# A second attention whose first batch is prepared inside the preceding down product: what it does to a one-core kernel

## The chip, the cores and the metric

The kernel runs on one core of a Trainium2 chip. The metric is the device time of one execution in microseconds (us); the kernel before takes 797.61 us (median of three runs, 797.24 to 797.83). The core has five engines that run their own instruction queues in order and meet only at semaphores: PE (matrix products; PEld is its weight load), DVE (vector), ACT (scalar, activations), POOL (general) and SP (which only issues DMAs here).

## What is computed

The input x is 8 batches of 256 rows by 256 columns, in all 2048 rows, held as 16 tiles of 128 rows. Four layers follow one another, each adding to x:

```
x = x + xattn0(layernorm(x), ctx, ctx)          # attention among the 16 heads of one row
x = x + ffn0(layernorm(x))                      # quantised: gate, up, sigmoid, down
x = x + xattn1(layernorm(x), ctx, ctx, Wq..Wo)  # the second attention: 16 heads, 256 keys per batch
x = x + ffn1(layernorm(x))                      # 8 experts, each row goes to one of them

ffn0(x):  x = qdq(x); up = qdq(x @ up.T); gate = qdq(x @ gate.T)
          gate = qdq(gate * sigmoid16(gate)); o = qdq(gate * up); return o @ down.T
xattn1:   Q = z @ Wq.T + bq;  K = ctx @ Wk.T + bk;  V = ctx @ Wv.T + bv
          softmax(Q K^T / 4) V per head, then @ Wo.T + bo
```

The change sits at the seam between ffn0's down product and xattn1.

## The kernel before, in words

**Buffers.** `arena` is one large buffer of 24576 words per partition. During ffn0 its first half is G (the gate, later the product that goes into the down product) and its second half U (the up side). Later stages lay their own tiles over it. `stackT[par][w]` holds, for even (par 0) and odd (par 1) batches, the turned queries (w = 0) and keys (w = 1) of all 16 heads; before the change all four lie in the first 8192 words, hence inside G. `W1`, the first expert weights (4 MB), are loaded to words 8192 to 16384. PSUM has 8 banks of 512 words; the down product uses banks 6 and 7, and the side steps of the second attention use the same two as `side`.

**The down product** (lines 1056 to 1067 on ACT, 1560 to 1582 on DVE, 2123 to 2136 on PE). It runs over 16 row tiles t. ACT's `product(t)` scales a tile of G (L1060). DVE's `product_int(t)` takes off the rounding constant (L1564). PE's `down(t)` makes 12 matmuls into bank 6 or 7 (L2128). DVE's `residual(t)` adds the result to X (L1568) and takes the tile's statistics (L1571). Two buffers exist of each, so `product_int(t+1)` may be made while `down(t)` runs, but not before `down(t-1)` has ended. On all three engines tiles 2 to 15 are a loop.

**The seam.** Once tile 15 is done, DVE finishes the split of the first batch's keys, computes mean and reciprocal deviation of all 16 tiles (`norm_stats(5)`, L1205 to L1225, with one square root on ACT, L1071) and normalises the first batch (`zs(0)`, L1613). Then the steps of the list `FIRST` run on PE, ACT and DVE: "parts 4" to "parts 7" turn the keys (8 transposes each, L2172, taken out of PSUM by L548, alternately on ACT and DVE), "turn z" turns the normalised rows (4 transposes, L2146; copy on ACT, L1082), "project" makes the queries (8 matmuls, L2162), DVE adds the bias (L1625), ACT and DVE split the queries into three bfloat16 terms (`high_parts` L1097, `rest_parts` L1588, `mid_parts` L1102, `low_parts` L1594), and "parts 0" to "parts 3" turn them. POOL meanwhile waits for the last residual, clears the value buffers (L699, L702), places the first batch's values (`place_values`, L687), adds the key bias of batch 1 (`add_key_bias`, L669) and, once the last side step is out of PSUM, makes the high parts of batch 1's keys (`key_high`, L675).

**The rounds.** `round_` then runs once per batch over 16 heads h. PE's `first_scores` (L2213) of head h waits until the maximum of head h-2 is taken; DVE takes row maxima (`row_max`, L1661), every fourth head they are split and turned (`max_parts`, L1669, L1671; L2249; L1702), PE makes the scores a second time four heads later (L2225, L2227), ACT takes their exponential (L1114), PE weighs the values (L2241). The side steps for the next batch are spread over the round by the table `PLAN`; `zs(v+1)` comes behind head 0. Round 0 belongs to batch 0.

Of the kernel before, what the change touches and what calls it, by code (L numbers as in the profile page):

```python
# [8 lines left out]
BF16 = mybir.dt.bfloat16  # L9
# [7 lines left out]
P = 128  # L17
# [58 lines left out]
def build(nc, A, out):  # L76
# [17 lines left out]
    with es:  # L94
# [3 lines left out]
        def sem(name):  # L98
            return es.enter_context(nc.semaphore(name))
# [216 lines left out]
        def before_on(bank, kind, k):  # L316
# [42 lines left out]
        stackT = [[arena[0:NP6, 2048 * (2 * par + w):2048 * (2 * par + w) + 2048].bitcast(BF16)  # L359
                   .rearrange("p (h n) -> p h n", h=H) for w in range(2)] for par in range(2)]  # L360
# [81 lines left out]
        FIRST = ["parts 4", "parts 5", "parts 6", "parts 7", "turn z", "project", "parts 0", "parts 1", "parts 2", "parts 3"]  # L442
# [46 lines left out]
        W1 = arena[:, 8192:8192 + E * KD * F1].rearrange("p (n f) -> p n f", f=F1)  # L489
# [3 lines left out]
        b2B = arena[:, E * F1:E * F1 + E * D].rearrange("p (e d) -> p e d", e=E)  # L493
# [32 lines left out]
        EZ0 = E * (F1 + D)  # L526
# [25 lines left out]
        def _(pool):  # L552
# [167 lines left out]

            for step in FIRST:
                steps[BANK[step]].next()
# [119 lines left out]
        def _(act):  # L842
# [219 lines left out]

            product(0, 0)
# [29 lines left out]
            def high_parts(h):  # L1093

                act.wait_ge(ev6, steps[0].now())
                act.wait_ge(ev7, steps[1].now())
                act.copy(parts(0, "high")[:, H * h:H * (h + 1)], qkf[:, 0, h].rearrange("p (j d) -> p j d", d=HD)  # L1097
                         .unsqueeze(2).broadcast_to((P, H, 3, HD))).then_inc(high_ready, 1)

            def mid_parts(v):  # L1100
                act.wait_ge(rest_ready, 2 * v + 2)
                act.copy(parts(0, "mid"), rest[:, 0:512].rearrange("p (j d) -> p j d", d=HD)  # L1102
                         .unsqueeze(2).broadcast_to((P, HP * H, 2, HD))).then_inc(mid_ready, 1)

            def deviation(k, a=0, b=T):
                act.wait_ge(var_ready, k)
                act.activation(rstd[:, a:b], var[:, a:b], ACT.Sqrt).then_inc(sd_ready, 1)
# [14 lines left out]
            def round_(v, par, before=True, after=True):  # L1122
                for h in range(H):
                    b, _, hb = lagged(v, par, h, LAG)
                    if h == 4 and before:
                        take_half(v - 1, 1)
                    if h >= LAG or before:
                        exp(b, hb)
                    if not after and h == 2:
                        deviation(6, 0, EARLY)  # L1130
                    for step in planned(h, before, after):
                        side_step(step, v + 1, 1 - par)
                    if after and h in (3, 4):
                        high_parts(h - 3)
                    if after and h == 6:
                        mid_parts(v + 1)
                    if h == 12:
                        take_half(v, 0)

            for step in FIRST:  # L1140
                side_step(step, 0, 0)
                if step == "project":
                    for h in range(HP):
                        high_parts(h)
                    mid_parts(0)
# [16 lines left out]
            deviation(7, EARLY, T)  # L1162
# [35 lines left out]
        def _(dve):  # L1198
# [374 lines left out]
            product_int(0, 0)  # L1573
            product_int(0, 1)
            residual(0, 0)
            with dve.Fori(1, T // 2) as i:
                st.enter(i, 1, 2)
                product_int(i, 0)
                residual(2 * i - 1, 1)
                product_int(i, 1)  # L1580
                residual(2 * i, 0)
                st.leave(T // 2 - 1)
# [14 lines left out]
            rest_parts(0, 1)  # L1597
# [78 lines left out]
            def round_(v, par, half, before=True, after=True):  # L1676
                for h in range(H):
                    row_max(v, h)
                    if after and h == 0:
                        zs(v + 1)  # L1680
                    if not after and h == 2:
                        norm_stats(6, 0, EARLY)
# [31 lines left out]
            zs(0)  # L1714
            for step in FIRST:
                side_step(step, 0, 0)
                if step == "project":
                    rest_parts(0, 0)
                    low_parts(0, 0)
# [17 lines left out]
            norm_stats(7, EARLY, T)  # L1737
# [158 lines left out]
        def _(pe):  # L1896
# [235 lines left out]
            down(0, 0)  # L2132
            down(0, 1)
            with pe.Fori(1, T // 2) as i:
                down(i, 0)
                down(i, 1)
# [134 lines left out]

            for step in FIRST:
# [115 lines left out]
```

## Time and profile before

| | |
|---|---|
| median of 3 runs | 797.61 us |
| the profiled execution: its own time | 793.15 us |
| its span, first to last instruction | 791.1 us, so 2.05 us lie around it |
| PE busy / DVE / ACT / POOL | 637.4 / 530.2 / 417.8 / 210.4 us |
| mean granted clock of PE | 0.918 of full speed |
| the down product, first to last matmul | 337.24 to 381.98 us |
| first scores of the second attention | 406.18 us |

All times of the trace below count from the start of the span. In a row of the timeline or the chain the first number is the start, the second the duration; in brackets stands how long the engine had been idle and what released it.

### The profile page before, as it was taken

Reading aid. Unit: us, or ns where it says so; the run is one execution under the profiler, and the core shown is the slowest. Engines: PE = TensorE matmul, PEld = TensorE weight load, DVE = VectorE, ACT = ScalarE, POOL = GpSimd, SP = SyncE. Lnnn points to the kernel's source line nnn. Section 1 sums busy time; section 2 is a strip of 40 time slices with the busy share of each in tenths; the row PEclk is TensorE's granted clock in tenths of the full one; section 3 lists DMA queues with packets and bytes.
Section 4 is the critical chain, followed back from the end, with each engine's and each line's share of the span. In section 5 each row is a group of like instructions: output and inputs, shape, how many; then the busy total and the mean of one; then the engine's idle time right before and its main releaser. Section 6 shows DMA issues by size and latency. Waiting matters only on the chain.

```text
span 791.1 us, 16285 instructions
## 1 busy us (share of the span) xinstructions
PE 637.4 (81%) x5592; PEld 483.6 (61%) x5593; DVE 530.2 (67%) x1167; ACT 417.8 (53%) x662; POOL 210.4 (27%) x247
## 2 busy tenths in 40 slices
PE   3479879884999958799658988898888785199996
PEld 3367757663444437688546766666666554189995
DVE  8787777677345999645557787787787633635553
ACT  7477867664437989634127655655565441012221
POOL 1362949100002860100220220220120000136662
PEclk9699999997899989989869999999999995579998
DMA  8820000001000010000500000000006221023330
GB/s 229 239 44 2 2 2 2 2 2 54 0 0 0 0 54 0 1 0 0 211 2 2 2 1 2 0 0 0 0 30 209 71 108 62 24 69 102 102 96 22
DMA packets 28566, 34.60 MB, mean 44 GB/s; under 512 B 6034, under 2 KB 23700, under 8 KB 28388
## 3 DMA queue, kind: packets, MB, share of 16 engines
q1 hardware_dynamic: 25572, 25.79, 10.7%
q0 software_dynamic: 2944, 8.13, 3.5%
q8 instruction: 33, 0.54, 0.3%
q14 instruction: 17, 0.14, 0.1%
HBM read 25.72 MB, written 7.47 MB: 42 GB/s over the span
## 4 chain that ended last, share of the span: by engine, by line
PE 56%; DVE 22%; ACT 12%; issue 8%; DMA 0%; POOL 0%; DVEq 0%; ACTq 0%; POOLq 0%
PE PS L2060 6%; PE PS L2327 6%; PE PS L2128 6%; PE PS L2337 5%; PE PS L2241 4%; PE PS L2213 2%; PE PS L2225 2%; PE PS L2172 2%; PE PS L1937 2%; DVE negm L1661 2%; PE PS L2227 2%; PE PS L2187 2%; DVE neg L1313 2%; PE PS L2162 2%; PE PS L2000 2%
## 5 line engine op out<-in xcount | busy, mean ns | idle before, releaser
L1661 DVE TENSOR_REDUCE negm<-PS 128x2 f32<-128x512 f32 x128 | 86.9, 686 | 24.0 <-PE PS L2213 22.8
L2060 PE MATMUL PS<-zT,wspace 128*128 (+1 forms) x192 | 85.6, 609 | 2.8 <-DVE zT L1461 2.8
L2060 PEld LDWEIGHTS PS<-zT,wspace 128*128 128x128 f32 x192 | 37.4, 196 | 49.7 <-issue 41.4
L2225 PE MATMUL PS<-arena 96*128 96x256 bf16 x256 | 64.5, 278 | 2.7 <-ACT sig L1114 1.8
L1114 ACT ACTIVATE pt_more<-PS 128x512 f32<-128x512 f32 x64 | 38.2, 598 | 49.7 <-PE PS L2227 48.1
L2227 PE MATMUL PS<-sig,select_row 96*128 96x256 bf16 x256 | 64.1, 277 | 0.0
L889 ACT ACTIVATE sig<-PS 128x512 f32<-128x512 f32 x64 | 38.4, 600 | 34.9 <-PE PS L1989 34.8
L1313 DVE TENSOR_REDUCE neg<-PS 128x4 f32<-128x512 f32 x64 | 43.9, 686 | 16.6 <-PE PS L1957 16.1
L1465 DVE TENSOR_REDUCE amax<-arena (+1 forms) x48 | 32.7, 681 | 30.2 <-ACT arena L962 30.0
L740 POOL DMA_INDIRECT arena<-rows_zx,row_src x23 | 24.6, 1072 | 106.0 <-DVE row_src L1836 99.3
L2172 PE MATMUL PS<-identb,zT 128*96 128x128 bf16 x512 | 41.6, 228 | 13.3 <-DVE zT L1594 6.8
L2213 PE MATMUL PS<-arena 96*128 96x256 bf16 x256 | 50.0, 278 | 2.1 <-DVE arena L548 1.8
L1176 ACT ACTIVATE wspace<-PS,b1T 128x128 f32<-128x128 f32 x46 | 14.4, 364 | 67.9 <-PE PS L2327 67.9
L2327 PEld LDWEIGHTS PS<-work,arena 128*128 128x128 f32 x368 | 47.8, 204 | 3.1 <-ACT work L1170 2.0
L2327 PE MATMUL PS<-work,arena 128*128 128x128 f32 x368 | 48.5, 288 | 1.2 <-ACT work L1170 1.2
L962 ACT ACTIVATE arena<-PS,qs 128x512 f32 (+1 forms) x48 | 33.4, 696 | 28.5 <-PE PS L2060 26.0
L2172 PEld LDWEIGHTS PS<-identb,zT 128*96 128x96 bf16 x512 | 37.1, 129 | 17.7 <-issue 12.0
L2128 PE MATMUL PS<-wspace,work 128*128 128x256 f32 x192 | 44.7, 398 | 3.9 <-DVE work L1564 3.9
L675 POOL CAST zT<-arena 128x1536 bf16 (+1 forms) x8 | 11.8, 1469 | 131.3 <-DVE arena L548 131.2
L653 POOL TENSOR_SCALAR sig<-sig 128x512 f32<-128x512 f32 x24 | 15.4, 641 | 113.1 <-ACT sig L980 113.1
L2128 PEld LDWEIGHTS PS<-wspace,work 128*128 128x128 f32 x192 | 38.5, 201 | 9.9 <-DVE work L1564 4.1
L1937 PE MATMUL PS<-identb,wspace 128*96 128x128 bf16 x352 | 26.6, 235 | 21.2 <-DVE wspace L1299 11.8
(300 smaller groups left out, 1668.3 us busy)
## 6 DMA issues: line engine op xcount, KB each, us to landing
arena<-in_L_ffn_W_dram SPq DMA_DIRECT2D x2, 4096.0 KB, 13.9
zT<-in_ctx_dram SPq DMA_DIRECT2D x4, 512.0 KB, 9.1
X<-in_x_dram SPq DMA_DIRECT2D x4, 512.0 KB, 9.5
rows_zx<-X SPq DMA_DIRECT2D x4, 512.0 KB, 4.1
rows_zx<-zT SPq DMA_DIRECT2D x4, 512.0 KB, 3.1
arena<-work SPq DMA_DIRECT2D x4, 400.0 KB
pt_more<-in_ctx_dram SPq DMA_DIRECT2D x1, 1024.0 KB, 5.2
zT<-in_ctx_dram SPq DMA_DIRECT2D x1, 1024.0 KB, 5.2
```

Of the source, the lines that this page charges most:

```text
L889: act.activation(prob[b % 4], PS[:, 2 + b % 2, :], ACT.Exp, scale=float(HD) ** -0.5).then_inc(a_exp, 1)
L1313: dve.tensor_reduce(neg0[:, m % 2, 4 * k:4 * k + 4], PS[:, b % 2, :].rearrange("p (c k) -> p c k", c=NC), AX.X, ALU.max, negate=True).then ...
L1661: dve.tensor_reduce(negm[:, :, h], s_bank[h % 2], AX.X, ALU.max, negate=True).then_inc(max_done, 1)
L1937: ins = pe.transpose(bank[:, P * h:P * h + P], part_buf[slot(u)][:, 8 * half + h].rearrange("p a d -> p (a d)"), identb[:])
L2060: ins = pe.matmul(PS[:, f, :], wT[:, k, P * f:P * f + P], zT[:, k, ds(cc * CH, CH)], start=(k == 0), stop=(k == KD - 1))
L2128: ins = pe.matmul(PS[:, 6 + par, 0:D], ok[par][:, f, :], downT[:, f, :], start=(f == 0), stop=(f == KF - 1))
L2172: ins = pe.transpose(bank[:, S * q + P * h:S * q + P * h + P], stack[:, m // 4, j, :, :].rearrange("p c d -> p (c d)"), identb[:])
L2213: ins = pe.matmul(s_bank[h % 2][:, q, :], stackT[par][0][:, h, P * q:P * q + P], stackT[par][1][:, h, :], start=True, stop=True)
L2225: pe.matmul(st_bank[h % 2][:, k, :], stackT[par][1][:, h, P * k:P * k + P], stackT[par][0][:, h, :], start=True, stop=False)
L2227: ins = pe.matmul(st_bank[h % 2][:, k, :], select_row[:, h, :], negT[h // LAG % 2], start=False, stop=True)
L2327: ins = pe.matmul(PS[:, 2 + 2 * (f // 2) + par, P * f:P * f + P], w1e[par][:, k, P * f:P * f + P], ezT[par][:, k, :], start=(k == 0), stop ...
L2337: ins = pe.matmul(PS[:, 6 + par, 0:D], hT[par][:, f, :], W2[:, ds(e * K1 + f, 1), :].rearrange("p a d -> p (a d)"), start=(f == 0), stop=( ...
```

## The change

The steps of `FIRST` go into the down product, at fixed places of its 16 tiles, and the loops over the tiles are written out on ACT, DVE and PE. Behind the matmuls of tile 6 PE turns the normalised rows, behind 7 it projects, behind 8 comes "parts 4", behind 9 "parts 5" and "parts 6", behind 10 "parts 7", behind 13 "parts 0", behind 14 "parts 1"; "parts 2" and "parts 3" follow the last tile. They use the PSUM banks 0 to 5. For that the first batch's statistics are made alone (`norm_stats(5, 0, HP)`, two tiles, at t = 4), those of the other 14 tiles in round 0 (`norm_stats(6, HP, T)`, behind the maximum of head 0 and ahead of `zs(1)`). POOL waits until all eight groups of parts have been turned (`f_parts`), before it adds the key bias of batch 1 and makes its high parts. Since G is still read then, the even stacks move to the start of U, W1 moves into the words 4096 to 12288, and the places of the expert biases and gathered rows follow. The normalised rows of batch 0 lie in `small` (`zz0`).

```diff
-        stackT = [[arena[0:NP6, 2048 * (2 * par + w):2048 * (2 * par + w) + 2048].bitcast(BF16)
-                   .rearrange("p (h n) -> p h n", h=H) for w in range(2)] for par in range(2)]
+        stackT = [[arena[0:NP6, at + 2048 * w:at + 2048 * w + 2048].bitcast(BF16)
+                   .rearrange("p (h n) -> p h n", h=H) for w in range(2)] for at in (KF * N, 0)]
...
-        FIRST = ["parts 4", "parts 5", "parts 6", "parts 7", "turn z", "project", "parts 0", "parts 1", "parts 2", "parts 3"]
+        EARLY_PARTS = (4, 5, 6, 7, 0, 1, 2, 3)
+        zz0 = small[:, 0:512].rearrange("p (h d) -> p h d", h=HP)
...
+        def early_bank(m):
+
+            return 2 + m % 4 if m > 3 else m
...
-        W1 = arena[:, 8192:8192 + E * KD * F1].rearrange("p (n f) -> p n f", f=F1)
+        W1 = arena[:, 4096:4096 + E * KD * F1].rearrange("p (n f) -> p n f", f=F1)
...
-            for step in FIRST:
-                steps[BANK[step]].next()
+            pool.wait_ge(f_parts, 8)
             round_(0, 0, 0, before=False)
...
             product(0, 0)
             product(0, 1)
-            with act.Fori(1, T // 2) as i:
-                product(i, 0)
-                product(i, 1)
-
-
-            act.wait_ge(var_ready, 5)
-            act.activation(rstd[:], var[:], ACT.Sqrt).then_inc(sd_ready, 1)
+            for t in range(2, T):
+                product(t // 2, t % 2)
+                if t == 4:
+                    deviation(5, 0, HP)
+                if t == 7:
+                    act.wait_ge(f_turned, 1)
+                    act.copy(zTb, PS[:, 0, :].rearrange("p (k n) -> p k n", k=KD)).then_inc(f_copied, 1)
+                if t == 9:
+                    act.wait_ge(f_biased, 1)
+                    for h in range(HP):
+                        high_of(h).then_inc(high_ready, 1)
+                if t == 10:
+                    early_half(4)
+                if t == 11:
+                    early_half(6)
+                if t == 12:
+                    mid_parts(0)
+            early_half(0)
+            early_half(2)
...
+            deviation(6, HP, T)
             round_(0, 0, before=False)
...
+            for t in range(2, T):
+                product_int(t // 2, t % 2)
+                residual(t - 1, (t - 1) % 2)
+                if t == 2:
+                    dve.memset(nst[:], 0.0).then_inc(init_ready, 1)
+                    dve.wait_ge(b_in, 96)
+                if t == 3:
+                    rest_parts(0, 1)
+                if t == 4:
+                    norm_stats(5, 0, HP)
+                if t == 5:
+                    for h in range(HP):
+                        ins = normalise(h, zz0[:, h, :])
+                    ins.then_inc(zz_ready, 1)
+                if t == 6:
+                    low_parts(0, 1)
+                if t == 8:
+                    dve.wait_ge(f_projected, 1)
+                    dve.tensor_tensor(qkf[:, 0], PS[:, 1, :].rearrange("p (h d) -> p h d", h=HP),
+                                      bqk[:, 0:1, :].broadcast_to((P, HP, D)), ALU.add).then_inc(f_biased, 1)
+                if t == 10:
+                    early_half(5)
+                if t == 11:
+                    rest_parts(0, 0)
+                if t == 12:
+                    early_half(7)
+                if t == 13:
+                    low_parts(0, 0)
+            early_half(1)
             residual(T - 1, 1)
-            low_parts(0, 1)
-
-
-            dve.memset(nst[:], 0.0).then_inc(init_ready, 1)
-            norm_stats(5)
-            dve.wait_ge(b_in, 96)
+            early_half(3)
...
                     row_max(v, h)
+                    if not before and h == 0:
+                        norm_stats(6, HP, T)
                     if after and h == 0:
                         zs(v + 1)
...
+            def early_parts(m):
+
+                if m == 4:
+                    pe.wait_ge(low_ready, 1)
+                if m == 0:
+                    pe.wait_ge(low_ready, 2)
+                if m == 1:
+                    pe.wait_ge(f_biased, 1)
+                if m in (2, 3):
+                    pe.wait_ge((f_even, f_odd)[m % 2], 1)
+                bank = PS[0:NP6, early_bank(m), :].bitcast(BF16)
+                for q in range(4):
+                    for h in range(HP):
+                        j = h * H + 4 * (m % 4) + q
+                        ins = pe.transpose(bank[:, S * q + P * h:S * q + P * h + P],
+                                           stack[:, m // 4, j, :, :].rearrange("p c d -> p (c d)"), identb[:])
+                ins.then_inc(f_parts, 1)
+
+            for t in range(T):
+                down(t // 2, t % 2)
+                if t == 6:
+                    pe.wait_ge(zz_ready, 1)
...
+                    ins.then_inc(f_turned, 1)
+                if t == 7:
+                    pe.wait_ge(f_copied, 1)
...
+                    ins.then_inc(f_projected, 1)
+                if t == 8:
+                    early_parts(4)
+                if t == 9:
+                    early_parts(5)
+                    early_parts(6)
+                if t == 10:
+                    early_parts(7)
+                if t == 13:
+                    early_parts(0)
+                if t == 14:
+                    early_parts(1)
+            early_parts(2)
+            early_parts(3)
...
-            for step in FIRST:
-                side_step(step, 0, 0, 1)
-            for k in range(2):
-                pe.wait_ge(ev_side[k], steps[k].now())
+            pe.wait_ge(f_even, 4)
+            pe.wait_ge(f_odd, 4)
             round_(0, 0, 1, before=False)
```

`early_half(m)` copies a turned group out of its PSUM bank as L548 did, even m on ACT (counted by `f_even`), odd m on DVE (`f_odd`).

## Rows read from the trace of the kernel before

**Rows 1.** Page, part 2: granted clock of PE in 40 slices of 19.8 us.
```profile
PEclk9699999997899989989869999999999995579998
```

**Rows 2.** Stretches: length, busy us (instructions) of PE, PEld, DVE, ACT, POOL, PEclk, DMA, GB/s.
```profile
335.00:342.00 7.00, 4.76 (x11) 3.86 (x12) 1.60 (x3) 3.89 (x4) 1.65 (x2) 0.61 0.00 0
342.00:382.01 40.01, 39.97 (x182) 34.66 (x181) 21.30 (x45) 13.60 (x13) 0.71 (x1) 0.98 0.00 0
382.01:406.18 24.17, 11.13 (x77) 8.69 (x77) 10.64 (x25) 7.33 (x9) 4.83 (x6) 0.65 0.49 174
```

**Rows 3.** The chain that ended last, 330 to 415 us: start, us, what.
```profile
337.24 44.74 PE PS L2128 x192
...
406.18 0.41 PE PS L2213 x2
```

**Rows 4.** Timeline, one tile of the down product in its steady run.
```profile
353.63 0.48 DVE L1568 SCALAR_TENSOR_TENSOR X<-PS,qs,X 128x256 f32 x1 [1.08 <-PE PS L2128]
354.25 0.43 DVE L1571 BATCH_NORM_STATS2 stats<-X  x1
354.73 0.56 DVE L1564 TENSOR_SCALAR work<-work 128x768 f32<-128x768 f32 x1
355.46 1.03 ACT L1060 ACTIVATE work<-arena,magic,qs 128x768 f32 x1 [1.70 <-DVE work L1564]
```

**Rows 5.** The chain in rounds 0 and 1: the steps of PE that are moved.
```profile
418.40 0.66 PE PS L2172 x8
...
424.10 0.45 PE PS L2172 x8
...
436.64 0.66 PE PS L2146 x4
438.61 1.73 PE PS L2162 x8
```

**Rows 6.** Timeline: statistics late in the kernel, POOL idle; first, seventh and last instruction.
```profile
661.01 0.17 DVE L1205 TENSOR_TENSOR mean<-stats 128x4 f32<-128x4 f32 x1
...
661.72 0.16 DVE L1213 SCALAR_TENSOR_TENSOR var<-tmp,var 128x4 f32<-128x4 f32 x1
...
662.96 0.16 DVE L1225 TENSOR_TENSOR rstd<-rstd,tmp 128x4 f32<-128x4 f32 x1
```

**Rows 7.** Timeline of the seam: ACT's table load, and steps of ACT and DVE.
```profile
374.50 1.28 ACT L1071 ACT_TABLE_LOAD   x1
...
380.50 0.67 DVE L1588 TENSOR_TENSOR wspace<-arena,zT 128x512 f32<-128x512 f32 x1
...
387.75 0.73 DVE L1613 TENSOR_SCALAR wspace<-X,mean,rstd 128x256 f32<-128x256 f32 x2
...
397.46 1.56 ACT L1097 CAST zT<-wspace 128x768 bf16<-128x768 f32 x2 [4.72 <-DVE wspace L1625]
...
404.97 1.01 ACT L548 COPY arena<-PS 96x1024 bf16<-96x1024 bf16 x1 [1.18 <-PE PS L2172]
405.43 0.69 DVE L548 COPY arena<-PS 96x1024 bf16<-96x1024 bf16 x1 [1.10 <-PE PS L2172]
```

**Rows 8.** Timeline of the seam: statistics on DVE while POOL works.
```profile
384.78 1.26 POOL L687 TENSOR_TENSOR wspace<-arena,bvo 128x512 f32<-128x512 f32 x1
...
385.20 0.88 DVE L1219 TENSOR_TENSOR tmp<-rstd 128x16 f32<-128x16 f32 x1
...
386.00 1.26 POOL L669 TENSOR_TENSOR arena<-arena,bqk 128x512 f32<-128x512 f32 x1
386.11 1.19 DVE L1221 TENSOR_TENSOR tmp<-tmp,var 128x16 f32<-128x16 f32 x1
```

**Rows 9.** Timeline: the start of round 0.
```profile
406.28 1.46 POOL L675 CAST zT<-arena 128x1536 bf16<-128x1536 f32 x1 [19.02 <-DVE arena L548]
406.61 0.69 DVE L1661 TENSOR_REDUCE negm<-PS 128x2 f32<-128x512 f32 x1 [0.49 <-PE PS L2213]
...
408.13 0.68 DVE L1661 TENSOR_REDUCE negm<-PS 128x2 f32<-128x512 f32 x1
```

More of the change, by code:

```diff
@@ L1061, in product, with early_half, high_of, mid_parts @@
                                scale=qs[:, 9:10]).then_inc(om_ready, 1)
+            def early_half(m):
+                act.wait_ge(f_parts, EARLY_PARTS.index(m) + 1)
+                act.copy(stackT[0][m // 4][:, 4 * (m % 4):4 * (m % 4) + 4, :].rearrange("p h n -> p (h n)"),
+                         PS[0:NP6, early_bank(m), :].bitcast(BF16)).then_inc(f_even, 1)
+            def high_of(h):
+                return act.copy(parts(0, "high")[:, H * h:H * (h + 1)], qkf[:, 0, h].rearrange("p (j d) -> p j d", d=HD)
+                                .unsqueeze(2).broadcast_to((P, H, 3, HD)))
+            def mid_parts(v):
+                act.wait_ge(rest_ready, 2 * v + 2)
+                act.copy(parts(0, "mid"), rest[:, 0:512].rearrange("p (j d) -> p j d", d=HD)
+                         .unsqueeze(2).broadcast_to((P, HP * H, 2, HD))).then_inc(mid_ready, 1)
+            def deviation(k, a=0, b=T):
+                act.wait_ge(var_ready, k)
+                act.activation(rstd[:, a:b], var[:, a:b], ACT.Sqrt).then_inc(sd_ready, 1)
             product(0, 0)
             product(0, 1)
-            with act.Fori(1, T // 2) as i:
-                product(i, 0)
-                product(i, 1)
-            act.wait_ge(var_ready, 5)
-            act.activation(rstd[:], var[:], ACT.Sqrt).then_inc(sd_ready, 1)
+            for t in range(2, T):
[17 more added lines that the diff above has]
+            early_half(2)
             steps = Steps(), Steps()
@@ L1096, in high_parts @@
                 act.wait_ge(ev7, steps[1].now())
[L1097 to L1107, printed above, removed]
+                high_of(h).then_inc(high_ready, 1)
             def exp(b, h):
@@ L1138, in round_ @@
                         take_half(v, 0)
-            for step in FIRST:
[L1141 to L1145, printed above, removed]
+            deviation(6, HP, T)
             round_(0, 0, before=False)
@@ L1159, in _ @@
                 side_step(step, B + 1, 1)
-            deviation(7, EARLY, T)
+            deviation(8, EARLY, T)
             for step in LATE:
@@ L1571, in residual @@
                 st.mark(dve.bn_stats(stats[:, ds(t, 1), :].rearrange("p a d -> p (a d)"), x_tile(t)))
[L1573 to L1582, printed above, removed]
             both = rest.rearrange("p (j d) -> p j d", d=HD)
@@ L1712, in round_ @@
                         low_parts(v + 1, 0)
[L1714 to L1719, printed above, removed]
             round_(0, 0, 0, before=False)
@@ L2130, in down @@
                 ins.then_inc(down_done, 1)
[L2132 to L2136, printed above, removed]
+            def early_parts(m):
[18 more added lines that the diff above has]
+                    pe.wait_ge(zz_ready, 1)
+                    for c in range(KD):
+                        for h in range(HP):
+                            ins = pe.transpose(PS[:, 0, S * c + P * h:S * c + P * h + P], zz0[:, h, P * c:P * c + P],
+                                               ident[:])
+                    ins.then_inc(f_turned, 1)
+                if t == 7:
+                    pe.wait_ge(f_copied, 1)
+                    for h in range(HP):
+                        for c in range(KD):
+                            ins = pe.matmul(PS[:, 1, D * h:D * h + D], zTb[:, c, P * h:P * h + P], attnT[:, 0, c, :],
+                                            start=(c == 0), stop=(c == KD - 1))
+                    ins.then_inc(f_projected, 1)
[12 more added lines that the diff above has]
+            early_parts(3)
             steps = Steps(), Steps()
@@ L2269, in _ @@
             pe.wait_ge(b_in, 96)
-            for step in FIRST:
-                side_step(step, 0, 0, 1)
-            for k in range(2):
-                pe.wait_ge(ev_side[k], steps[k].now())
+            pe.wait_ge(f_even, 4)
+            pe.wait_ge(f_odd, 4)
             round_(0, 0, 1, before=False)
```

20 lines of the change are left out of this document (14 added, 6 removed).

## The prediction, made before the changed kernel ran

> **What bounds the kernel now.** I read the page first: the granted clock of PE is near full but in a few places, and one of them, the 20th and 21st slice (0.8 and 0.6; 376 to 415 us), is the seam between the down product and the second attention [rows 1]. Then the chain of waits there: one unbroken piece of 44.74 us of down-product matmuls ends at 381.98, and the next piece of PE work that belongs to a round, the first scores, begins at 406.18 [rows 3]. So the seam is 24.20 us long. The busy times by stretch say what it is made of: in the 24.17 us no engine is busy for more than 11.13, PE ran at 0.65 of its clock, and the work went from engine to engine; in the 40 us before, PE was busy all of the time (39.97 of 40.01), DVE for 21.30, ACT for 13.60 and POOL for 0.71 [rows 2]. The down product is bound by PE, the seam by a serial chain. A tile of the down product shows the room: DVE adds the residual (0.48), takes statistics (0.43, ending 1.05 after the tile's matmuls), makes the next operand (0.56), then idles until the next tile is out, 1.08 before this one; a tile thus takes about 2.6 to 2.7 [rows 4]. That idle time per tile, plus whatever PE is given to do between two tiles, is what a step on DVE may take there without holding PE.
>
> **The sum, part by part.** All of it against the profiled execution: 793.15 us, span 791.1. The median is 4.46 us above it, and I move it by the same difference.
>
> Steps on PE. What PE now does between the tiles it does instead of matmuls, so it lengthens the down product: "turn z" 0.66, "project" 1.73, and six groups of parts at 0.45 each at full clock, 0.66 as the other price seen [rows 5]; six times 0.55 is 3.3. Sum 5.7 (5.1 to 6.4). Beside the moved cost stands a gain: in the seam the same steps ran at a lower clock [rows 2].
>
> Steps on DVE and ACT. The key split of 0.67, two normalisations 0.73, and PSUM copies of 0.69 each stand alone behind one tile [rows 7], below the idle 1.08 [rows 4]: nothing. The bias addition waits for "project", but PE has tile 8 to do meanwhile, so 0.7 and the operand's 0.56 fit into 2.6. ACT is idle for more than half of each tile [rows 4]; its splits (two in 1.56) and copies (1.01) [rows 7] delay the next product by less than a tile, and PE's inserted steps stretch just those tiles. If this cover were gone, a hold would cost the excess over 1.08, a few tenths each.
>
> One piece does not fit: the first batch's statistics at t = 4. The chain, seen with POOL idle, lasts 2.11 from the first to the end of the last instruction [rows 6]. Behind it in DVE's queue waits the operand of tile 5, and behind that PE. 2.11 less 1.08 is about 1.0; with the queue's small gaps I take 1.2. ACT's product for tile 5 now stands behind the square root, which comes about 1.1 into the chain; 1.03 later [rows 4] it is there just as the chain ends, so it adds nothing. The table for the square root was loaded in before right behind the last product, ten microseconds ahead of its use and not behind the wait [rows 7]; here it would be loaded behind product 4, with two tiles' time. Bounds of the stall: 0, and 1.2 + 1.28 = 2.5 if the load stood behind the wait.
>
> The tail. After tile 15 PE turns two more groups (1.1), DVE copies the last one (0.69), ACT the one before (1.01, begun 0.5 earlier) [rows 5, 7]: 1.9 with the hand-overs, 2.1 at most. Residual 15 on DVE (1.05 [rows 4]) lies beside.
>
> So the first scores come at 381.98 + 1.2 + 5.7 + 1.9 = 390.8 instead of 406.18: 15.4 earlier (bounds 13.2 to 17.4).
>
> What is given back. The statistics of the other 14 tiles, in before part of the seam, now stand on DVE between the maximum of head 0 and `zs(1)`. Behind them on DVE wait the normalisation of batch 1 and the maxima of heads 1 to 3; PE waits there for the maximum of head 0 to be followed by that of head 1, since it has two banks of scores, and everything later in the round waits for these maxima. In before the second maximum began 1.52 after the first [rows 9]; the statistics go in between. Alone they cost 2.11 [rows 6]. But they are not alone. POOL's work hangs on the last residual, not on the seam: in before its placing of values began 2.80 after the last tile and the key bias came straight behind it, and each time one short two-input instruction of DVE (0.17 when alone) lasted until POOL's instruction ended: 0.88 until 386.08, 1.19 until 387.30 [rows 8]. In before that happened inside the seam. Now POOL would run the values until 4.06 after the last tile, the key bias until 5.28, and `key_high` (1.46 [rows 9]), which no longer waits for the seam's end, until 6.75. The statistics begin 3.0 after the last tile (tail 1.9, scores 0.43, maximum 0.69 [rows 9]), right into this. If three instructions in a row slip through at each of POOL's boundaries and only pairs with the form of rows 8 are held, the last four go on at 6.75 and end at 7.5: 4.5 in all. If one passes at each boundary, four or five stages are left at 6.75 (1.95 by rows 6) and it ends at 8.7: 5.7. I take 5.0, near the row that shows the hold. Bounds 2.1 to 5.7.
>
> The Trainium skill, "SBUF — State Buffer", section "SBUF: two separate sides", says that DVE and GpSimd share one port pair as an exclusive lock, held for the whole instruction, and that a DVE instruction with two SBUF inputs is held only by a GpSimd one that reads SBUF. The holds agree with it: 0.88 and 1.19 for 0.17 [rows 8]. By it the instruction that ends the variance is held as well, so that the chain's second half, 1.4 long [rows 6], starts only at 6.75: 5.1 in all, and the sum would be 0.1 worse. It is the rule that speaks against this change.
>
> Everything else. POOL's new wait for the eight groups stands ahead of the key bias of batch 1 only; the groups are turned 1.1 after the last tile, and POOL is busy until 4.06, so it costs nothing. SP issues the load of W1 at the same event as before, the last residual; its landing was not waited for in the seam, and only the address changes. PE falls idle in the statistics of round 0 and may lose its clock, but it ran at a low clock around this point in before, too [rows 1]: 0 taken, 0.5 as a bound.
>
> Net: 15.4 less 5.0 is 10.4. The profiled execution goes to 782.7, the median to 797.61 - 10.4 = 787.2. Bounds: 17.4 - 2.1 = 15.3 gives 782.3; 13.2 - 5.7 - 0.5 = 7.0 gives 790.6.
>
> **Rivals.** (a) *The statistics in round 0 are not held*, or round 0 has slack behind its first heads that takes part of them. For it: holds depend on which engine comes first, and POOL could be the one that is held. Against: rows 8, twice. Then 15.4 - 2.1 = 13.3, 784.3.
> (b) *The down product stalls more than once.* One order per queue means a late step holds all behind it: the table load behind its wait (1.28), POOL's key copy meeting DVE's operand, waits of PE for copies in the two tiles with "turn z" and "project". For it: in the tightest tiles the room is only a few tenths. Against: the tiles with the most steps also have PE work inserted. A further 3.4, the time that would leave the net at 7.0: 790.6.
> (c) *The steps are not hidden.* Had DVE or ACT to be waited for behind every inserted step, the seam would only be cut into pieces: 797.6. Against: 21.30 and 13.60 busy of 40.01 [rows 2].
> (d) *Slower, through PE's clock.* The place is tiles 4 to 8, where PE is held and then changes between kinds of work. When PE had been idle ahead of the down product, it began at the lower level (0.61 over 335 to 342 [rows 2]). A tile at 1.2 GHz takes 2.6 longer than one at 2.4; from four such tiles on the 10.4 are used up; with eight, it is 797.6 + 10.4 = 808. Against: the hold is 1.2, the one that cost the clock ahead of the down product stands in a stretch with PE busy 4.76 of 7.00 at reduced clock, and between 342 and 382 the clock was back at 0.98 [rows 2].
>
> **How the numbers follow.** Forecast 0.55, (a) 0.20, (b) 0.15, (c) 0.05, (d) 0.05. Predicted 787.2. The range takes the forecast's bounds, (a) and (b): 783.5 to 791.2; outside are (c), (d) and the corners of the bounds. A measurement of this kernel can tell about 0.2% (1.6 us) from no change: faster by more than that 0.90, within it 0.05, slower 0.05.
>
> **What would show it.** Right: down product from 337.2 to about 388.9, PE's only gap of about a microsecond behind tile 4, first scores at 390 to 391.5, and in round 0 a gap of some 6 us between the maxima of heads 0 and 1, in which short DVE instructions last until POOL's end. Wrong: PE gaps in tiles 6 to 14 (b, c), a clock below 0.9 there (d), or a chain of statistics of about 2 us in round 0 (a). The prediction falls, too, if round 0 gets shorter or longer for a reason behind head 3, which I take as unchanged.

## The result, and the profile after

The changed kernel takes 786.67 us (median of four executions, 781.02 to 789.68) against 797.42 for the kernel before (four, 787.85 to 797.83); the ratio is 0.9894, with a 95% interval of 0.9844 to 0.9943. Twelve more executions of it gave a median of 787.20, beside 793.14 for 17 of before, ratio 0.991 (0.9877 to 0.9942). So it is faster, by about one per cent, and the forecast of 787.2 is met in the median. The executions of one kernel lie up to 10.0 us (before) and 8.7 us (after) apart, though, nearly as much as the gain, and that is the part of the story that the prediction did not have.

The profiled execution of after took 786.61 us, span 784.7; that of before 793.15 and 791.1 us. The two differ by 6.4 us in the span, not by the 10.4 of the sum; for this pair the forecast was 782.7, and 3.9 of it is missing. The chain that ended last shows the down product as it was meant to be: PE goes from tile to inserted step to tile without a pause, but for one place. Columns are start, us, what.

```profile
337.69 12.03 PE PS L2170 x48
...
352.82 0.57 DVE work L1588
353.39 0.04 issue
353.43 5.45 PE PS L2170 x24
358.88 0.44 PE PS L2198 x4
359.32 2.59 PE PS L2170 x12
361.91 1.73 PE PS L2205 x8
363.64 2.59 PE PS L2170 x12
366.23 0.45 PE PS L2188 x8
366.67 2.65 PE PS L2170 x12
...
384.67 2.66 PE PS L2170 x12
387.33 0.02 issue
...
389.08 0.39 PE PS L2297 x2
```

L2170 is the down product (L2128 before), L2198 "turn z", L2205 "project", L2188 the parts, L2297 the first scores. The last tile ends at 387.33 and the first scores begin at 389.08, 1.75 us later; in before that step took 24.20 us [rows 3]. The same by stretches (length, then busy us and instructions of PE, PEld, DVE, ACT, POOL, the granted clock, DMA and GB/s):

```profile
342.45:387.33 44.88, 43.74 (x242) 38.16 (x241) 26.91 (x67) 18.89 (x21) 1.24 (x1) 1.00 0.00 1
387.33:389.08 1.75, 0.88 (x17) 0.76 (x15) 1.54 (x3) 1.01 (x1) 1.18 (x1) 1.00 0.20 27
389.08:404.81 15.73, 8.35 (x36) 5.52 (x36) 12.72 (x26) 2.92 (x4) 8.37 (x9) 0.67 0.73 264
```

DVE and ACT rise from 21.30 and 13.60 [rows 2] to 26.91 and 18.89 in the down product, and PE stays busy for 43.74 of 44.88. The pause at 353.43 is the one that had been foreseen; the timeline gives its length in brackets:

```profile
352.62 0.16 DVE L1249 TENSOR_TENSOR rstd<-rstd,tmp 128x2 f32<-128x2 f32 x1
352.82 0.56 DVE L1588 TENSOR_SCALAR work<-work 128x768 f32<-128x768 f32 x1
...
353.43 5.45 PE L2170 MATMUL PS<-wspace,work 128*128 128x256 f32 x24 [1.14 <-DVE work L1588]
```

And the statistics of the other 14 tiles, in round 0, beside POOL:

```profile
389.49 0.69 DVE L1707 TENSOR_REDUCE negm<-PS 128x2 f32<-128x512 f32 x1 [0.56 <-PE PS L2297]
...
390.10 0.17 DVE L1229 TENSOR_TENSOR mean<-stats 128x14 f32<-128x14 f32 x1
390.12 1.29 POOL L695 TENSOR_TENSOR wspace<-arena,bvo 128x512 f32<-128x512 f32 x1
390.19 1.25 DVE L1230 TENSOR_TENSOR tmp<-stats 128x14 f32<-128x14 f32 x1
391.37 1.30 POOL L677 TENSOR_TENSOR arena<-arena,bqk 128x512 f32<-128x512 f32 x1
391.37 0.17 DVE L1231 TENSOR_TENSOR var<-stats 128x14 f32<-128x14 f32 x1
391.57 1.12 DVE L1233 TENSOR_TENSOR tmp<-tmp 128x14 f32<-128x14 f32 x1
...
392.88 1.50 POOL L683 CAST zT<-arena 128x1536 bf16<-128x1536 f32 x1 [0.22 <-POOL arena L677]
392.89 0.17 DVE L1237 SCALAR_TENSOR_TENSOR var<-tmp,var 128x14 f32<-128x14 f32 x1
...
393.62 0.80 DVE L1243 TENSOR_TENSOR tmp<-rstd 128x14 f32<-128x14 f32 x1
...
394.87 0.17 DVE L1249 TENSOR_TENSOR rstd<-rstd,tmp 128x14 f32<-128x14 f32 x1
...
395.73 0.68 DVE L1707 TENSOR_REDUCE negm<-PS 128x2 f32<-128x512 f32 x1
```

From 390.10 to 395.04 they take 4.94 us, where the same chain alone takes 2.11 [rows 6]. Three of its small instructions last 1.25, 1.12 and 0.80 instead of 0.17, each until an instruction of POOL has ended. The second row maximum begins 6.24 after the first, in before 1.52 [rows 9].

To compare kernels whose starts differ by some tenths, I use seven marks in each trace: A the first matmul of the down product, B the residual of its third tile, C and D the first two row maxima of round 0, E the first exponential of round 0, F the copy of the first half of batch 6's weighed values, late in round 6 (the 13th of 16 such copies), G the end of the span. In us:

| kernel | A to B | B to C | C to D | D to E | E to F | F to G |
|---|---|---|---|---|---|---|
| before | 11.21 | 58.16 | 1.52 | 9.00 | 186.45 | 187.54 |
| after | 9.46 | 42.34 | 6.24 | 9.08 | 187.29 | 192.65 |
| difference | -1.75 | -15.82 | +4.72 | +0.08 | +0.84 | +5.11 |

With A 0.45 later, these sum to the 6.4 us. B to E, where the edits lie, gives 11.0. The 5.11 are lost behind F, in the rest of round 6, the last round, the routing and the experts, where no instruction differs but in the places of its tiles.

### The profile page after: what moved, and what is told of

It reads as the page before. It is cut to its first block, busy times and chain, and to the rows that moved or that the text cites. A ratio compares the mean times of both kernels' runs of the same rounds, so it can differ in the third digit from the quotient of the medians.

```text
span 784.7 us, 16163 instructions
## 1 busy us (share of the span) xinstructions
PE 638.4 (81%) x5592; PEld 484.7 (62%) x5593; DVE 532.4 (68%) x1179; ACT 417.6 (53%) x663; POOL 209.8 (27%) x247
## 4 chain that ended last, share of the span: by engine, by line
PE 57%; DVE 19%; ACT 13%; issue 7%; DMA 1%; POOL 0%; DVEq 0%; ACTq 0%; POOLq 0%
PE PS L2102 7%; PE PS L2409 6%; PE PS L2170 5%; PE PS L2419 5%; PE PS L2325 4%; PE PS L2309 3%; PE PS L1979 2%; PE PS L2297 2%; PE PS L2311 2%; DVE negm L1707 2%; PE PS L2271 2%; PE PS L2143 2%; DVE neg L1337 2%; PE PS L2256 2%; PE PS L2246 2%
## 5 line engine op out<-in xcount | busy, mean ns | idle before, releaser
L2309 PE MATMUL PS<-arena 96*128 96x256 bf16 x256 | 66.1, 283 | 2.3 <-ACT sig L1143 1.8
L2311 PE MATMUL PS<-sig,select_row 96*128 96x256 bf16 x256 | 65.9, 283 | 0.0
L2297 PE MATMUL PS<-arena 96*128 96x256 bf16 x256 | 50.5, 281 | 2.2 <-DVE arena L556 1.0
L2170 PE MATMUL PS<-wspace,work 128*128 128x256 f32 x192 | 44.8, 390 | 5.1 <-DVE work L1588 5.1
L661 POOL TENSOR_SCALAR sig<-sig 128x512 f32<-128x512 f32 x24 | 15.4, 642 | 113.3 <-ACT sig L987 113.3
L2419 PE MATMUL PS<-arena,wspace 128*128 x184 | 43.5, 380 | 0.0
L2170 PEld LDWEIGHTS PS<-wspace,work 128*128 128x128 f32 x192 | 36.8, 195 | 10.6 <-DVE work L1588 5.7
L2030 PE MATMUL PS<-arena 121*128 121x128 bf16 x256 | 37.4, 223 | 2.9 <-DVE negt L1350 2.9
```

Of the source, the lines that this page charges most:

```text
L2170: ins = pe.matmul(PS[:, 6 + par, 0:D], ok[par][:, f, :], downT[:, f, :], start=(f == 0), stop=(f == KF - 1))
L2297: ins = pe.matmul(s_bank[h % 2][:, q, :], stackT[par][0][:, h, P * q:P * q + P], stackT[par][1][:, h, :], start=True, stop=True)
L2309: pe.matmul(st_bank[h % 2][:, k, :], stackT[par][1][:, h, P * k:P * k + P], stackT[par][0][:, h, :], start=True, stop=False)
L2311: ins = pe.matmul(st_bank[h % 2][:, k, :], select_row[:, h, :], negT[h // LAG % 2], start=False, stop=True)
L2419: ins = pe.matmul(PS[:, 6 + par, 0:D], hT[par][:, f, :], W2[:, ds(e * K1 + f, 1), :].rearrange("p a d -> p (a d)"), start=(f == 0), stop=( ...
```

## The experiments

They were run in three series on different chips: the first four, the next four, and the last two. The medians of before in them are 793.14, 793.34 and 796.21 us, so that wholes of different series are best compared by their ratios to before.

**The changed kernel again**, in more executions, to see whether the loss behind F belongs to it.

> The changed kernel once more, timed in more rounds. From the two traces: from the first matmul of the down product to the first exponential of the second attention before 79.9 us, after 67.1; at the end of round 6 the lead is still 11.6 us, but the two profiled executions differ by only 6.5, because in that of after PE's clock stood at its lower level for 65 us from the last round on, in that of before for 48. Theory (the seam): the ratio in more rounds is near (797.4 - 10.8)/797.4 = 0.9865, since the clock at the end falls one way or the other in both kernels. Rival (the change itself makes the end slower): the ratio stays near 786.6/793.15 = 0.9917, and the lower level at the end lasts some 65 us again.

Measured: 787.20 (783.09 to 791.02, 12 executions), ratio 0.991 (0.9877 to 0.9942). The profiled one has F to G 192.65 again, to the hundredth. That speaks for the rival, or for something in this kernel's timing that is alike in most executions; it doesn't settle which.

**POOL's work moved out of the way of the statistics.**

```diff
-            pool.wait_ge(x2_done, T)
-            pool.memset(wspace[:, 2048:2048 + 2 * KD * H * VW], 0.0).then_inc(v_clear, 1)
...
+            pool.wait_ge(low_ready, 1)
+            for par in range(2):
+                if par:
+                    add_key_bias(1, 1, 0)
+                    pool.wait_ge(x2_done, T)
...
+                if not par:
+                    place_values(0, 0, 0)
```

> From the changed kernel: POOL clears the first half of the value buffers, places batch 0's values and adds batch 1's key bias in the down product behind tile 6, so that behind the last tile only half of the clearing and the key split are left. Theory (DVE's statistics in round 0 last 4.96 us instead of 2.1 because POOL's instructions hold them): they take 2.1 to 2.6, the time between the first two row maxima falls from 6.24 to about 3.5, and the first exponential comes 2.5 earlier. Rival (the chain of small instructions and the hand-over to ACT is itself that long): 6.2 and no gain. Other rival: the work put into the down product holds DVE's operand there by up to 1.26 a piece, and PE shows new gaps of as much behind tiles 6 to 8, so that the gain goes.

Measured: C to D 4.02 instead of 6.24, D to E 8.94, B to E 55.31 instead of 57.66: 2.35 earlier, close to the 2.5 of the theory. The statistics now last 2.72, from 393.65 to 396.37, a little more than the 2.1 to 2.6 expected (and the maxima stand 4.02 apart, not about 3.5). What is left of the hold is one instruction, which waits for the end of POOL's key split (start, us, engine):

```profile
392.76 1.46 POOL L683 CAST zT<-arena 128x1536 bf16<-128x1536 f32 x1 [0.16 <-POOL wspace L713]
...
393.65 0.61 DVE L1234 TENSOR_TENSOR mean<-stats 128x14 f32<-128x14 f32 x1
394.18 0.17 DVE L1235 TENSOR_TENSOR tmp<-stats 128x14 f32<-128x14 f32 x1
...
396.20 0.17 DVE L1254 TENSOR_TENSOR rstd<-rstd,tmp 128x14 f32<-128x14 f32 x1
```

So the rival of a chain that is simply that long falls. The other rival came in part: in the down product the operand of tile 8 lasted 1.61 instead of 0.56, but PE was busy with "project" meanwhile, and B to C is 42.35, as in the changed kernel (42.34). The whole is 778.47 (775.5 to 778.9), ratio 0.9802 (0.9756 to 0.9848). That is 8.7 below the changed kernel, of which only 2.35 is explained by the edit; F to G is 183.77.

**The statistics cut up and moved.** The early ones cover four tiles, those of the other twelve go behind heads 3 and 5 in two halves, with ACT's square root ahead of the first exponential.

```diff
-                    norm_stats(5, 0, HP)
+                    norm_stats(5, 0, 2 * HP)
...
-                    if not before and h == 0:
-                        norm_stats(6, HP, T)
+                    if not before and h == 5:
+                        stats_second(6, 2 * HP, T)
...
+                    if not before and h == 3:
+                        stats_first(2 * HP, T)
```

> From the changed kernel: the early statistics cover the first four tiles, so that batch 1 can be normalised straight behind the first row maximum; those of the other 12 tiles are cut in two, the half up to the variance behind head 3 and the half behind the square root at head 5, where DVE waits 1.8 us for ACT. Theory (these statistics stand on the path that sets the end of round 0): the first two maxima come 6.24 apart now and about 2.8 to 3.3 then, since POOL still holds the two normalisations, and the first exponential comes about 3 earlier. Rival (round 0 has slack that takes the statistics): the maxima move, but the first exponential and the end of round 0 stay within 0.5.

Measured: C to D 3.22, D to E 8.94, B to E 54.55, 3.1 less than in the changed kernel, as the theory has it. At their new places both halves lengthen no stretch (E to F 187.07 beside 187.29). What stays of the 6.24 is the hold of the two normalisations: 2.69 for the pair, 0.73 in the changed kernel. So the statistics did stand on the path, and round 0 had no slack for them at head 0. The whole: 779.16 (777.13 to 785.44), ratio 0.9849 (0.9796 to 0.9901), F to G 185.98.

**The pause of PE in the down product removed**, by cutting the first statistics between tiles 4 and 5.

```diff
-                if t == 4:
-                    norm_stats(5, 0, HP)
-                if t == 5:
+                if t == 4:
+                    stats_first(0, HP)
+                if t == 5:
+                    stats_second(5, 0, HP)
+                if t == 6:
                     for h in range(HP):
```

> From the changed kernel: the statistics of the first two tiles are cut in two, the first half behind tile 3's residual as now, the square root and the second half one tile later, and the normalisation and the low parts of the keys each one tile later. Theory (PE's gap of 1.14 us ahead of tile 5 comes from the statistics being longer than DVE's idle time in one tile): the gap goes, the down product with its inserted steps is 1.1 shorter, and the first scores come 1.1 earlier. Rival (DVE is late anyway, once it has more to do): the gap moves to tile 6 or 7, and nothing is gained.

Measured: B to C 41.11 instead of 42.34, 1.23 less. What is left of the pause are two of 0.1 us. The whole is 782.94 (782.6 to 783.23), ratio 0.9871 (0.9827 to 0.9915), F to G 187.54, as long as in before.

**The places alone**, on the kernel before.

```diff
-        W1 = arena[:, 8192:8192 + E * KD * F1].rearrange("p (n f) -> p n f", f=F1)
+        W1 = arena[:, 4096:4096 + E * KD * F1].rearrange("p (n f) -> p n f", f=F1)
...
-                    for w in range(2)] for par in range(2)]
+                    for w in range(2)] for at in (KF * N, 0)]
```

> The kernel before with the moved places alone: even stacks at the start of U, W1 at word 4096, biases and gathered rows behind. Theory (places cost nothing): the time from the first matmul of the down product to the first exponential stays 79.9, each round as before, and the whole within the spread of before, 788 to 799. Rival (W1 or the stacks at the new places meet other work): a stage of the attention or the experts is longer by 0.5 or more.

Measured: 793.39 (787.65 to 797.86) beside 793.34 for 29 executions of before, ratio 1.0009 (0.9967 to 1.0052); no stage differs by more than 0.05 us, F to G is 187.57. The places cost nothing.

**A pure delay in the changed kernel**: one extra product on ACT ahead of the down product, then two. It changes nothing but the moment at which what depends on it happens.

```diff
+            held = sem("held")
+            for k in range(1):
+                act.activation(om[0], G[:, :, 0:P], ACT.Identity, bias=magic[:], scale=qs[:, 9:10]).then_inc(held, 1)
+                act.wait_ge(held, k + 1)
             product(0, 0)
```

> The changed kernel with ACT's first product of the down product made one extra time (1.0 to 1.1 us of pure delay, nothing else). From the end of round 6 to the last instruction the profiles so far took 187.5 (before), 192.7 (after, twice), 183.8, 186.0 and 187.5 us (the three experiments), with PE's clock low for 48, 65, 34, 44 and 34 us in it, though no instruction of it differs. Theory (that part depends on where in time it falls against the changes of the clock, not on the change): with the delay it takes another length, by several us, most likely shorter than 192.7, and the whole does not simply rise by 1.1. Rival (the new order of the instructions makes the end slower): it stays at 192.2 to 193.1, and the whole rises by 1.1.

> The same with two extra products, 2.0 to 2.2 us of pure delay. Theory: the part behind round 6 takes another length again, about 184 to 188 going by the experiments whose last round fell alike, and the whole comes out faster than the changed kernel in spite of the delay. Rival: 192.2 to 193.1 again, and the whole 2.1 slower.

Measured with one: 781.70 (780.0 to 788.99, ten executions), ratio 0.9868 (0.9832 to 0.9904), F to G 183.73. That is 5.5 us *below* the 787.20 without it, from the first series, and the intervals of the two ratios overlap (0.9877 to 0.9942 there). With two: 788.24 (782.17 to 791.53, ten executions of the same series), ratio 0.9919 (0.9879 to 0.9959), F to G 192.68. The first speaks against the rival: the new order of the instructions can end as fast as 183.73. For the second my forecast of 184 to 188 was wrong: the end was as long as without a delay.

It goes against the theory itself, too. F came at 594.46 us of the span with one delay and at 594.61 with two, only 0.15 later, and the ends differ by 8.95. So where F falls, counted from the start of the execution, does not set the length, unless 0.15 us is enough to. In the order of F (592.10, 592.39, 592.84, 593.05, 594.46, 594.61 in six profiles of the changed kernel and its edits) the lengths are 192.65, 192.65, 183.77, 187.54, 183.73 and 192.68. Nor did these two executions move by the delay alone: F came 2.36 and 2.51 later than in the profile of after, and A by itself lies anywhere from 336.82 to 339.56 in the profiles without a delay. What the profiles do show is that the end takes one of a few lengths.

The stretches from F on, for before, after and the one delay, in this order (each in three: to the 15th copy of weighed values, to the 16th, to the end):

```profile
603.58:637.43 33.85, 26.94 (x250) 19.86 (x247) 22.71 (x64) 16.79 (x28) 0.00 (x0) 0.95 0.23 78
637.43:650.73 13.30, 11.42 (x96) 7.36 (x94) 3.51 (x11) 5.74 (x11) 0.00 (x0) 0.87 0.15 49
650.73:791.12 140.39, 104.45 (x662) 95.46 (x662) 66.45 (x190) 24.33 (x75) 52.31 (x46) 0.82 0.23 73
```

```profile
592.10:626.97 34.87, 28.04 (x250) 20.64 (x247) 22.75 (x64) 16.79 (x28) 0.00 (x0) 0.90 0.23 77
626.97:643.11 16.14, 14.62 (x96) 9.20 (x94) 3.51 (x11) 5.85 (x11) 0.00 (x0) 0.61 0.16 54
643.11:784.75 141.64, 105.86 (x662) 96.60 (x662) 66.72 (x190) 24.38 (x75) 51.27 (x46) 0.80 0.22 70
```

```profile
594.46:629.91 35.45, 28.50 (x250) 20.58 (x247) 22.76 (x64) 16.80 (x29) 0.00 (x0) 0.90 0.22 75
629.91:641.71 11.80, 9.92 (x96) 6.95 (x94) 3.51 (x11) 5.73 (x11) 0.00 (x0) 1.00 0.17 55
641.71:778.19 136.48, 100.32 (x662) 92.30 (x662) 66.66 (x190) 24.33 (x75) 51.28 (x46) 0.86 0.24 75
```

PE has the same 250, 96 and 662 matmuls in all three. DVE, ACT and POOL are busy for the same time within 1.1 us. What differs is the granted clock, and with it PE's busy time: in the second stretch 0.87, 0.61 and 1.00 give 13.30, 16.14 and 11.80 us, in the third 0.82, 0.80 and 0.86 give 140.39, 141.64 and 136.48. Over F to G as one stretch, with PE's 1006 matmuls in it, all twelve profiles (before, after and the ten runs) say the same:

| profiles | F to G | PE busy | granted clock |
|---|---|---|---|
| POOL early; one delay | 183.77, 183.73 | 138.69, 138.74 | 0.88 |
| statistics moved; before with the delay | 185.99, 186.00 | 141.26, 141.59 | 0.85, 0.86 |
| before; places; pause removed; three edits | 187.54, 187.57, 187.54, 187.43 | 142.81, 142.77, 142.93, 143.04 | 0.84, 0.84, 0.85, 0.85 |
| after, twice; two delays; three edits with the delay | 192.65, 192.65, 192.68, 192.62 | 148.52, 148.55, 148.49, 148.51 | 0.80 |

DVE is busy for 92.7 to 93.1 us there in every profile, ACT for 46.9 to 47.0, POOL for 51.1 to 52.3, and the DMA share is 0.22 or 0.23: only PE's time moves with the length. And it is no matter of one kernel: of the 63 executions of before beside the ten runs, the five shortest (787.68 to 787.92) have a mean granted clock of 0.923 or 0.924, those of 797.06 and more (to 799.38) one of 0.903 to 0.909.

**The three edits together.** They are those of the second to the fourth experiment, with the two halves of the first statistics over four tiles.

> The three edits to the changed kernel together: POOL's work early, the statistics of four tiles in two halves behind tiles 3 and 4, the others in two halves behind heads 3 and 5. From the third residual to the first exponential 57.66 in the changed kernel; alone the edits gave 2.35, 3.1 and 1.27. Theory (the first two remove the same hold, partly): max to max falls from 6.24 to about 1.6, the stall of 1.14 is gone, so 57.66 - 4.6 - 1.2 = 51.8; the whole some 5.8 below the changed kernel at like ends, 777 to 782. Rival (another engine is next): POOL's key split, which still waits for the turned groups, is late for the rest of the keys, and DVE waits for it up to 1 us.

Measured: C to D 1.58 (1.52 in before), D to E 8.58, B to E 51.28, 6.4 less than in the changed kernel; the forecast was 51.8. POOL's key split ends at 389.28 and the rest of the keys starts at 391.33, so the rival did not come. The whole is 774.75 (770.82 to 781.83, six executions), ratio to before 0.9777 (0.9718 to 0.9837), the lowest here beside 0.9776 of the last run. F to G is 187.43.

**The same delay in the kernel before, and in the three edits together.** The edit is that of the first delay.

> The kernel before with ACT's first product of the down product made one extra time (1.0 to 1.1 us of pure delay). The same delay made the changed kernel 5 us faster, through the part behind round 6 (192.7 to 183.7 us). Theory (that part of either kernel depends on where it falls in time): here, too, it moves by more than the delay, so 187.5 becomes another length between 183.7 and 192.7. Rival (the kernel before doesn't have this, its end is always about 187.5): the end stays at 187.5 and the whole rises by 1.1, from 793.3 to 794.4.

> The three edits together, with the same delay of 1.0 to 1.1 us. From the third residual to the first exponential it stays 52.5 (to 53.2, if the clock falls otherwise). Theory: the part behind round 6 changes from 187.4 by more than 1, up or down, and the whole with it. Rival: 187.4 again, and the whole 1.1 above 774.75.

Measured: before with the delay 795.55 (791.76 to 798.03, ten executions) beside 796.21 for 17 executions of before, ratio 0.9998 (0.9973 to 1.0022), an interval that holds a rise of 1.1 us as well as none. F to G is 186.00 instead of 187.54. The three edits with the delay: 778.57 (773.86 to 781.94, six), ratio 0.9776 (0.9735 to 0.9816), the same as without it, F to G 192.62 instead of 187.43. B to E is 51.93 there; the 52.5 that I expected to stay was no reading of the run without delay, which has 51.28.

Both profiles bear out that the end is not a constant of a kernel. That the delay changed it, they don't show: each is one execution, and the executions of one kernel differ by as much. What speaks for an effect of the delay on most executions is the pair of one delay and two, of the same series: medians of 781.70 and 788.24, 6.5 apart where one more product takes 1.1.

## Why the prediction was right, and where it was lucky

**The moved PE work**: 5.7 foreseen (5.1 to 6.4). The chain shows 0.44 for "turn z", 1.73 for "project" and 0.45 for a group of parts. The distances of the residuals, 2.59 in an undisturbed tile, are 5.12 longer in all at the eight steps inside the down product: at the lower bound, with PE's clock at 1.00 throughout.

**The stall at t = 4**: 1.2 foreseen; PE's gap is 1.14, the residuals of the two tiles around it come 1.40 later in all, and 1.23 was gained when the statistics were cut. The table load stood ahead of the wait, as read from rows 7: at 344.52, the square root at 351.60.

**The tail**: 1.9 foreseen, 1.75 measured.

**First scores**: 15.4 earlier foreseen. From B to C it is 15.82. Seen from A it is 17.6, because the mean clock over the seven us around its start was 0.76 instead of 0.61 [rows 2]. That isn't the change's doing: in the later runs of the changed kernel and its edits A to B is anything from 9.46 to 11.13. The forecast's upper bound of 17.4 was mis-added; its own terms (no stall, 5.1, 1.9) give 17.2.

**What is given back in round 0**: 5.0 foreseen (2.1 to 5.7), 4.72 measured from C to D. The chain itself takes 4.94 instead of 2.11. Here the bet on the row that shows the hold [rows 8] decided the sum: by the other end, 2.1, it would have been 2.6 off. The course lay between the forecast's two cases: one instruction passed at POOL's first boundary (391.37), three at the second (392.62 to 392.89).

The Trainium skill, "SBUF — State Buffer", section "SBUF: two separate sides", has whichever of the two starts first take the port pair for its whole instruction. The traces agree that one of the two goes through and the other waits; which of them, the recorded starts don't tell. In the changed kernel DVE's variance began at 392.89, 0.01 after POOL's key split, and yet it lasted 0.17 and was not held (the key split lasted 1.50, and DVE's next instruction with two inputs, at 393.62, was held, to 0.80). In the run with one delay both began at 395.02, the key split lasted 1.46, and the variance was held for all of it:

```profile
395.02 1.46 POOL L683 CAST zT<-arena 128x1536 bf16<-128x1536 f32 x1 [0.22 <-POOL arena L677]
395.02 1.48 DVE L1241 SCALAR_TENSOR_TENSOR var<-tmp,var 128x14 f32<-128x14 f32 x1
```

There C to D is 6.92 instead of 6.24. Such a race of hundredths is worth 0.7 us, and both outcomes (4.72 and 5.40 more than in before) lie between the 4.5 and the 5.7 of the forecast's two cases.

**The net**: 10.4 foreseen, 11.0 measured from B to E. Rivals (a), (c) and (d) fell: the statistics are held, the steps are hidden, the clock stayed at 1.00 from 342.45 to 389.08. Of (b) nothing came beyond the one pause.

**The step that failed** is "Everything else": it treats the rest of the kernel as a constant that is only moved, with 0 and a bound of 0.5 for the clock, and looks for the clock in round 0 alone. The instructions of the rest are constant, its time is not. Behind F it was 187.54 in the profile of before and 192.65 in that of after, one of a few lengths that go with the granted clock in all twelve profiles. So the difference of the two profiled executions was 6.4, that of the first medians 10.75, and in the larger samples it was 5.9 in the medians (7.1 by the ratio).

That the median met 787.2 so nearly is luck in good part. The sum started from 797.61, a median of three; the next 17 executions of before gave 793.14, and 10.4 less than that is 782.7. The start was 4.5 too high, the end of the changed kernel, in both its profiles, 5.1 longer than the sum has it, and the two errors cancel. The mechanism at the seam and its size, 10.4 against 11.0, were right; the time of a whole execution carries a term of up to 9 us (183.7 to 192.7) that the sum had no line for. The sentence that a measurement can tell 1.6 us from no change falls with it: four executions of before lie between 787.85 and 797.83.

**What stays open.** What makes an execution take one of these ends and not another. The profile with one delay and that with two reach F at nearly the same moment and end 9 us apart, so it is hardly F's place in the execution alone; what sets the moment at which the clock changes was not tried. Why most executions of a kernel agree (with one delay, eight of ten lie between 780.0 and 783.0) isn't known either.

Of the 0.84 lost between E and F, 0.70 is lost in the first 26 us, up to the second copy. The clock is no part of that (0.87, then 1.00, in both kernels). 0.33 of it is one more hold of the same kind: two normalisations in round 1 last 2.02 instead of 1.69, beside a key split of POOL that begins together with them, at 422.94, where in before it began 0.30 ahead.

## What to carry to other kernels

A serial seam that stands behind a stage bound by one engine can be put into that stage for little more than that engine's own share of it (here 5.1 us of PE), if each piece on the others is shorter than the idle time of its engine in one tile. The piece that isn't costs about its excess (from 2.11 less 1.08 a stall of 1.2 was foreseen, a gap of 1.14 measured), and cutting it in two takes most of that away. Before small vector work is placed on the path, look at what POOL does at that moment: here 2.1 us of statistics became 4.9, and moving POOL's work gave 2.35 back, moving the statistics 3.1, both with the cut 6.4. And compare two kernels by marks in the trace around the change, beside the whole: between one delay and two, 1.1 us of difference, the medians of the whole lie 6.5 apart, and B to E differs by 0.14 (58.22 and 58.36).

## What the runs showed that was not expected

The end of the kernel, the same 1006 matmuls of PE behind F, took 183.7 to 192.7 us, and over twelve profiles its length went with the granted clock, 0.88 to 0.80 of full speed. Between the 15th and the 16th copy the clock was at 0.61 (a mix of the two levels, 1.2 and 2.4 GHz) in the changed kernel and at 1.00 with one delay, for the same 96 matmuls: PE was busy for 14.62 of 16.14 us in the first case and for 9.92 of 11.80 in the second.
